# First experts: the order of the h and the x halves on ScalarE, VectorE and TensorE

## The edit

In the first experts alone, three orders are changed. On ScalarE and VectorE the split of the transposed h of g-1 stands before the split of the transposed x of g+1. On TensorE the transposes of h stand before those of x. And in `down` the wait for the low part of h is the last of its three waits. No instruction is added or removed, and no buffer changes.

```diff
@@ scalar
                 def tile(g, e, owner, own=None, nxt=None):
-                    keep_x(g + 1)
                     if owner is not None:
                         keep_h(g - 1)
+                    keep_x(g + 1)
                     if nxt:
                         split(*nxt, 0)
                     until(act, gu_r, g + 1)
@@ vector
                 def tile(g, begun, own=None, nxt=None):
-                    low_x(g + 1)
                     if begun:
                         low_h(g - 1)
+                    low_x(g + 1)
                     if nxt:
                         split(*nxt, 0)
                     until(dve, sg_r, g + 1)
@@ tensor
                 def down(g, e):
-                    until(pe, hlo_r, g + 1)
                     until(pe, dnlo_r, e + 1)
                     if not isinstance(g, int) or g > 0:
                         until(pe, y_r, g)
+                    until(pe, hlo_r, g + 1)
@@ tensor
                 with pe.Fori(1, pairs) as p:
                     before, now = expert_of(pe, 2 * p - 2), expert_of(pe, 2 * p)
                     down(2 * p - 2, before)
+                    hidden(2 * p - 1)
                     transposes(p, 1)
-                    hidden(2 * p - 1)
                     up(2 * p, 0, now)
                     before, now = expert_of(pe, 2 * p - 1), expert_of(pe, 2 * p + 1)
                     down(2 * p - 1, before)
+                    hidden(2 * p)
                     transposes(p + 1, 0)
-                    hidden(2 * p)
                     up(2 * p + 1, 1, now)
```

## The computation

```python
def _L0_ffn_ref(hidden_states, gate_kernel, gate_proj, up_proj, down_proj):
    TOP_K = 8
    NUM_EXPERTS = 32
    ...
    sorted_inputs = jnp.take(x2d, token_rows, axis=0)
    group_sizes = jnp.bincount(flat_experts, length=NUM_EXPERTS).astype(jnp.int32)
    w0 = jax.lax.ragged_dot(sorted_inputs, gate_proj, group_sizes, preferred_element_type=jnp.float32)
    w1 = jax.lax.ragged_dot(sorted_inputs, up_proj, group_sizes, preferred_element_type=jnp.float32)
    inter = jax.nn.silu(w0) * w1
    expert_out = jax.lax.ragged_dot(inter, down_proj, group_sizes, preferred_element_type=jnp.float32)
    ...
    output = jnp.einsum('BKE,BK->BE', per_token.astype(jnp.float32), routing_weights.astype(jnp.float32))
    return output.reshape(B, S, D)
...
x = x + jnp.tanh(g_xattn[0]) * _L0_xattn_ref(_layernorm(x, axis=-1), ctx_512, ...)
x = x + jnp.tanh(g_ffn[0]) * _L0_ffn_ref(_layernorm(x, axis=-1), ...)
x = x + jnp.tanh(g_xattn[1]) * _L1_xattn_ref(_layernorm(x, axis=-1), ctx_512, ...)
x = x + jnp.tanh(g_ffn[1]) * _L1_ffn_ref(_layernorm(x, axis=-1), ...)
```

## Baseline

| | us |
|---|---|
| median of 3 runs | 2933.28 |
| lowest and highest | 2930.81, 2936.02 |
| profiled execution | 2929.99 |
| its span | 2928.3 |

### One profiled run, no edit

The page is one execution under the profiler, slowest core; times in us unless marked ns, Lnnn a source line. Parts: engine busy times, 40 slices in busy tenths (PEclk is TensorE's granted clock), DMA queues, the critical chain, the costliest instruction groups (busy, mean ns, idle before and its releaser), DMA issues. The chain is left out here.

```text
span 2928.3 us, 49032 instructions
## 1 busy us (share of the span) xinstructions
PE 2390.2 (82%) x11148; PEld 1800.7 (61%) x11149; DVE 1504.3 (51%) x2976; ACT 1180.8 (40%) x2092; POOL 1224.0 (42%) x1158
## 2 busy tenths in 40 slices
PE   5532777777777774499999999999999998589997
PEld 3321666666666663366666666666666665478997
DVE  5651333333333333566666666666666665443675
ACT  4321433443443342344444444444444443232554
POOL 1773232232323233244444444444444444056665
PEclk7755999999999897699999999999999999589999
DMA  3677666666666665200000000000000000425885
GB/s 125 239 279 273 137 137 143 143 140 135 146 136 138 139 136 128 106 15 15 1 15 15 15 15 15 15 15 15 15 15 15 15 1 11 181 58 135 243 245 135
DMA packets 132222, 285.38 MB, mean 97 GB/s; under 512 B 35216, under 2 KB 39696, under 8 KB 129936
## 3 DMA queue, kind: packets, MB, share of 16 engines
q0 software_dynamic: 43360, 101.25, 17.1%
q1 hardware_dynamic: 80112, 143.75, 14.9%
q10 hardware_dynamic: 8640, 39.33, 3.9%
HBM read 168.82 MB, written 115.43 MB: 97 GB/s over the span
## 5 line engine op out<-in xcount | busy, mean ns | idle before, releaser
L1508 POOL TENSOR_TENSOR X<-X,s_pT 128x512 f32<-128x512 f32 x256 | 323.1, 1304 | 518.7 <-ACT s_pT L1551 518.7
L766 POOL DMA_INDIRECT sum_a<-e_y,e_sidx x146 | 229.3, 1571 | 605.0 <-ACT e_y L813 426.0
L871 DVE TENSOR_TENSOR e_x_lo<-e_xt,e_x_hi 128x512 f32 (+1 forms) x147 | 101.7, 692 | 493.7 <-ACT e_x_hi L803 493.7
L813 ACT ACTIVATE e_y<-e_dn,e_meta 128x512 f32 (+1 forms) x146 | 100.4, 688 | 346.1 <-PE e_dn L942 346.1
L1712 PE MATMUL s_b<-s_pT,kv 128*128 128x512 f32 x512 | 230.2, 592 | 0.0
L938 PE MATMUL e_dn<-e_dw,e_hT_hi 128*128 x146 | 73.8, 505 | 187.5 <-DVE e_hT_lo L877 178.9
L927 PE MATMUL e_gu<-e_gw,e_x_hi 128*128 (+1 forms) x584 | 222.4, 381 | 1.0
L1613 DVE TENSOR_REDUCE s_top<-s_a 128x1 f32<-128x512 f32 x256 | 159.0, 684 | 102.2 <-PE s_a L1688 102.2
L928 PE MATMUL e_gu<-e_gw,e_x_hi 128*128 (+1 forms) x584 | 205.6, 352 | 0.0
L929 PE MATMUL e_gu<-e_gw,e_x_lo 128*128 (+1 forms) x584 | 203.8, 349 | 0.0
L1669 PE MATMUL s_a<-s_q,s_wqr 128*128 128x512 f32 x384 | 175.5, 592 | 3.2 <-DVE s_q L1590 1.8
(11 more groups left out here) (362 smaller groups left out, 6637.3 us busy)
## 6 DMA issues: line engine op xcount, KB each, us to landing
e_x<-slots SPq DMA_DIRECT2D x147, 256.0 KB, 2.5
f_raw_gu<-in_gu_b SPq DMA_DIRECT2D x17, 1408.0 KB, 6.3
e_raw_gu<-in_gu_a ACTq DMA_DIRECT2D x30, 768.0 KB, 5.2
e_raw_dn<-in_dn_a ACTq DMA_DIRECT2D x30, 512.0 KB, 3.3
f_raw_dn<-in_dn_b SPq DMA_DIRECT2D x17, 768.0 KB, 9.5
slots<-a_pad SPq DMA_DIRECT2D x33, 280.0 KB, 5.2
t_acc<-sum_a SPq DMA_DIRECT2D x8, 1024.0 KB
s_raw<-in_heads SPq DMA_DIRECT2D x16, 512.0 KB
```

The lines of the kernel that those rows point to most:

```text
L766: pool.indirect_dma_start(out=accs[s], out_offset=bass.IndirectOffsetOnAxis(ap=sidx[:, s:s + 1], axis=0), in_=y[:, s, :], in_offset=None, ...
L1508: pool.tensor_tensor(rows, rows, y[:, j, :], ALU.add).then_inc(x_r, 1)
```

## Timing with the edit

| | before, us | after, us |
|---|---|---|
| median | 2933.26 | 2845.66 |
| lowest and highest | 2930.81, 2936.02 | 2843.53, 2846.82 |
| span of the profiled execution | 2928.3 | 2841.1 |
| first to last down product of the stage | 849.6 (284.7 to 1134.3) | 761.5 (282.1 to 1043.6) |

The ratio is 0.97 with a 95% interval of 0.9683 to 0.9717: 87.6 us faster. The stage of the first experts alone got 88.1 us shorter, so next to nothing else moved.

What follows compares the result with a forecast made beforehand. The prediction took the ring through the wait for h's low part as the bound: 0.83 to 1.25 us shorter, limited by 1.07 idle to about 1.0, over 107 tiles 107 us off 2933.26, so 2826 us, range 2790 to 2862.

Steps and rivals of the forecast that it cites:

- this ring: Down product, result, x and h halves, next down product: 5.27 us in a plain tile, TensorE idling 1.07 of it.
- the prediction had 0.83: ScalarE and VectorE, h halves first: result's follow-up to the low part's end takes 1.11 us instead of 1.94, 0.83 less.
- TensorE's reorder adds no work: TensorE's transposes, h before x: claimed to add no work, though the transposes of h can wait for SiLU and product.
- the way to a slower kernel: TensorE's stall at h's transposes eats the gain, costs 0.3 us more in 146 tiles: near 2977 us; slower: chance 0.03.
- the cap: TensorE ahead of the down product: removing every wait for the low part of h would give 171.4 us at most.
- a sum of 107: Idle time ahead of the down product: about 1.0 us less in each of 107 waiting tiles, 107 us in all.

## Review

### Why the time and direction came right and parts of the sum did not

**The main cause: a ring was shortened.** Before, most down products waited for the low part of h (107 tiles, 171.4 us), and that waited on ScalarE and VectorE behind the two x halves, which nobody needed until a tile later. This closed a ring: a down product, its result on ScalarE, the high parts there, the low parts on VectorE, the next down product, 5.27 us in a plain tile, one without loading or splitting of weights (612.46 to 617.73). With the h halves put first on those two engines alone the kernel took 2817.1 us, 119 us less than before. With the wait for the low part put last in the down product alone it took 2870.6 us, 66 us less. With both it took 2810.9 us, 123 us less: the two don't add up, since with the order alone only 39 tiles still wait for the low part, 43.4 us in all. The prediction named this ring, and the trace shows it shortened. ScalarE's copy of h now starts 0.58 us after the result's start instead of 1.21 (614.33 to 615.54), and the low part starts 0.53 us after that copy instead of 1.04. From the result's start to the low part's end 1.53 us pass (620.17 to 621.70) instead of 2.66, so the order took 1.13 us out of the ring where the prediction had 0.83.

**Step that failed: "TensorE's reorder adds no work", priced at nothing.** The prediction saw that the transposes of h, now right behind the down product, could wait for SiLU and the product h, and put that aside as the way to a slower kernel. It is part of the result. With the transposes put back to x first and the rest of the change kept, the kernel took 2810.9 us instead of 2845.7: the exchange costs 35 us. In these traces TensorE's queue passes its waits and look-ups in the order of the program and runs ahead of the engine's matmuls: below it starts a look-up at 658.52 while the gate and up product runs until 659.50. At the wait for h it loses that lead. The queue's own records of one slow tile each, with what is passed after the down product starts, on the right in the kernel with the new order on ScalarE and VectorE alone (its down product waits for the low part of h first, as before):

```
changed kernel, down product starts 655.09   the order on ScalarE and VectorE alone, starts 645.74
655.78  h is ready (VectorE)                 646.16  wait for the rows of x passed
655.83  wait for h passed                    646.42  h is ready (VectorE)
656.83  last wait ahead of gate and up       646.56  wait for h passed
658.52  first look-up starts                 647.06  last wait ahead of gate and up
659.33  second look-up starts                648.75  first look-up starts
660.09  first wait of the next down          649.55  second look-up starts
660.79  next down product                    650.29  first wait of the next down
                                             650.99  next down product
```

The last wait ahead of the gate and up product is passed 1.74 us after the down product on the left and 1.32 on the right. In the changed kernel, the tiles of the loop's second half all pass the wait for h within 0.12 us of h's end. With x put first again and nothing else changed, waits for other things are passed while h is still being made, and these 72 tiles take 5.35 us instead of 5.80: 0.46 us each, 33 of the 35 us. Of the 0.46, 0.31 lie between the down product and the gate and up product (1.87 us instead of 2.17) and 0.14 in the idle time ahead of the next down product (1.12 instead of 1.26). The tiles of the first half take 4.71 us instead of 4.72, so they pay nothing. The timeline of the changed kernel shows the same tile as the engine sees it (start, duration, idle time ahead):

```profile
655.09 0.49 PE L938 MATMUL e_dn<-e_dw,e_hT_hi 128*128 x1 [0.39 <-issue]
...
655.57 0.21 DVE L887 TENSOR_TENSOR e_h<-e_gu,e_sg 128x64 f32<-128x64 f32 x1
...
656.12 0.39 PE L942 MATMUL e_dn<-e_dw,e_hT_lo 128*128 x1
...
656.35 0.27 PE L919 MATMUL e_ht<-ident,e_h 128*128 128x128 f32 x1
...
660.79 0.49 PE L938 MATMUL e_dn<-e_dw,e_hT_hi 128*128 x1 [1.29 <-issue]
```

The transposes of h start at 656.35, with no gap behind the down product, so the rows of the matmuls show no stall there. A part of the price appears 4 us later, in the 1.29 us under "issue".

**Second miss: the cap.** The prediction took the waiting for the low part of h, 171.4 us, as the most that could be removed, and of a plain tile's 1.07 us of idle time 1.0 in each of 107 tiles. It didn't ask what lay right behind that wait. TensorE's queue does two look-ups of expert numbers in each tile, some 0.75 us each from the start of one to what follows, then three waits 0.15 us and more apart, and in every second tile a branch. In the kernel before they ran hidden behind the wait for the low part (the down product of 617.73 had its look-ups done at 616.79, ahead of the low part at 616.99). Now 104.7 of 130.2 us of idle time ahead of the down products is put down to nothing but the engine's own instruction stream, and one more look-up per tile in the changed kernel raised the time by 74 us, to 2920.0 us. So of the idle time only 57 us went, against a sum of 107.

**Third miss, the other way: the clock.** The prediction had no term for it. In the kernel before, the granted clock was at half (1.2 GHz) for 119.7 us of the stage, in 35 stretches, 34 of which begin within 1.6 us of a down product ahead of which TensorE had stood idle for 1.9 to 2.6 us. In the changed kernel no idle time of the stage is longer than 1.5 us, and the clock stays at 2.4 GHz. That the clock is worth time by itself is shown by the kernel before with three idle-filling matmuls in each tile: granted clock 0.99, half clock for 20.5 us, 2912.8 us, 23 us faster with more work. "TensorE: Matmul & The Clock Gate" of the Trainium skill, section "A second HAM failure mode: psum-queue depth-cycling", tells of a kernel whose short idle times between groups of matmuls came often enough that the clock swung between its two levels. The trace of the kernel before agrees, with its 35 stretches at half clock in 849.6 us.

**How the sum closes.** The stage got 88.1 us shorter. TensorE's idle time ahead of the down products accounts for 57.3 us (187.5 less 130.2). The other 30.8 us lie inside the tiles. The gate and up product, from the start of its first matmul to the start of its last, takes 2.04 us on average where it took 2.17 (19 us over 144 tiles). From the down product to the gate and up product, the tiles of the loop's first half take 1.84 us instead of 2.11, and those of the second half, which stall for h, 2.17 instead of 2.11 (15 us together). With 54 us from there to the next down product that makes 88. The forecast of 107 us against a measured 87.6 is thus three errors that partly cancel: the h halves first and the late wait give 123 us instead of 107, with the clock in it and with less idle time removed than forecast, and the transposes' exchange takes 35 back. The direction came right for the reason given, the shortened ring; that the size came so near was partly luck. The range of 2790 to 2862 us held 2845.7 us. The prediction's way to a slower kernel, a stall at h that eats the gain and more, was wrong in size: the stall is there and took 35 of 123 us.

What stays open: the clock's share in the changed kernel. The 23 us of the kernel with filled idle time say that it is not nothing, but no run here holds the clock down in the changed kernel or up in the kernel before without adding work.

### What to carry to other kernels

When a wait closes a ring through several engines, put first on each engine what the ring needs, and last in the consumer the wait that comes last: both add no instruction, and here gave 123 us of 2934. Don't move the same thing forward on the engine whose queue also feeds everything else: here a wait that wasn't ready stopped the instruction queue while the engine still had work, and the lost lead, 0.46 us in each of 72 tiles, was paid later, in part as "issue" idle time. Before taking a wait's idle time as gain, look for what the waiting queue does meanwhile (look-ups, waits, branches): that is the next floor.

### What the runs showed of the hardware that I had not expected

- Look-ups of a register from memory on TensorE's queue take 0.30 us each, with the arithmetic around them some 0.75 us to what follows, and one more in each tile costs 0.52 us of it.
- Waits that are long satisfied pass 0.15 us apart on that queue, 0.25 us with register arithmetic between them; with the late wait moved behind the two others, and nothing else changed, the kernel took 66 us less over 146 tiles, the clock's part included.
- Work with no use can shorten a kernel: some 0.7 us of extra matmuls in each tile's idle time made the kernel 23 us faster, since the granted clock of the stage rose from 0.92 to 0.99.
- In the kernel before, the granted clock fell right behind long waits of TensorE: 34 of its 35 stretches at half clock in the stage begin within 1.6 us of a down product with 1.9 to 2.6 us of idle time ahead of it. There are 51 such idle times, so a long wait was not followed by a dip each time.
